# Moving routing work on GpSimd, splitting the projection, pacing scatters and reordering the last combine in a macaron transformer block

**Profiler page.** How to read it: one execution, slowest core, us unless ns; L and a number is a source line. 1 busy time by engine, 2 the same in 40 slices (tenths; PEclk the granted TensorE clock), 3 DMA queues, 4 the chain that set the end, 5 groups by cost and what they waited for, 6 DMA issues and landing times. The chain is left out here.

```text
span 2160.1 us, 64120 instructions
## 1 busy us (share of the span) xinstructions
PE 2029.4 (94%) x22864; PEld 1222.6 (57%) x22865; DVE 1835.5 (85%) x3826; ACT 1361.9 (63%) x3317; POOL 1344.3 (62%) x1961
## 2 busy tenths in 40 slices
PE   8799999779999999999999999999999989999966
PEld 5589999434444444444444444444444438999944
DVE  7887776677999999999999999999999985777644
ACT  5665555486666766666766766766766656555544
POOL 4777775434566596596586586586586574476543
PEclk8899999999999999999999999999999999999989
DMA  5354422482101201201211210110110114232135
GB/s 172 88 138 146 147 83 62 150 259 79 36 2 36 36 21 36 36 25 32 36 32 26 36 39 19 36 43 15 36 46 12 47 40 158 74 98 79 56 99 146
DMA packets 161413, 149.01 MB, mean 69 GB/s; under 512 B 51602, under 2 KB 135698, under 8 KB 160594
## 3 DMA queue, kind: packets, MB, share of 16 engines
q1 hardware_dynamic: 141984, 109.36, 19.8%
q0 software_dynamic: 17280, 35.56, 4.9%
q10 hardware_dynamic: 1874, 0.51, 0.1%
HBM read 86.76 MB, written 62.55 MB: 69 GB/s over the span
## 5 line engine op out<-in xcount | busy, mean ns | idle before, releaser
L1507 PE MATMUL ps_scores<-c_relw,arena_stats 64*64 64x512 f32 x4096 | 959.1, 599 | 0.0
L1958 ACT ACTIVATE arena_probs<-ps_scores,neg_max 128x512 f32<-128x512 f32 x1024 | 697.8, 684 | 406.9 <-DVE neg_max L1843 403.4
L1843 DVE TENSOR_REDUCE neg_max<-ps_scores 128x1 f32<-128x512 f32 x1024 | 655.0, 666 | 39.5 <-PE ps_scores L1507 35.7
L1495 PE MATMUL ps_scores<-arena_rows,arena_stats 64*64 64x512 f32 x2048 | 485.0, 598 | 16.8 <-POOL arena_stats L1433 11.4
L1495 PE MATMUL ps_scores<-c_batch,arena_stats 64*64 64x512 f32 x2048 | 476.7, 598 | 5.5 <-POOL arena_stats L1433 2.6
L1507 PEld LDWEIGHTS ps_scores<-c_relw,arena_stats 64*64 64x64 f32 x4096 | 276.4, 132 | 248.9 <-issue 189.2
L1640 DVE STREAM_TRANSPOSE arena_weights<-arena_probs 128x1024 f32<-128x1024 f32 x256 | 314.2, 1227 | 1.7 <-ACT arena_probs L1958 1.7
L1640 DVE STREAM_TRANSPOSE arena_results<-arena_probs 128x1024 f32<-128x1024 f32 x256 | 314.3, 1228 | 0.0
L1431 POOL TENSOR_TENSOR arena_stats<-c_batch,c_mask 128x128 f32<-128x128 f32 x256 | 121.7, 475 | 233.0 <-PE ps_scores L1507 232.8
L1431 POOL TENSOR_TENSOR arena_stats<-arena_rows,c_mask 128x128 f32<-128x128 f32 x256 | 123.0, 481 | 167.9 <-PE ps_scores L1507 164.9
L1495 PEld LDWEIGHTS ps_scores<-arena_rows,arena_stats 64*64 64x64 f32 x2048 | 131.2, 132 | 124.6 <-issue 84.0
(11 more groups left out here) (321 smaller groups left out, 4150.2 us busy)
## 6 DMA issues: line engine op xcount, KB each, us to landing
qkv_record<-f1c_rec SPq DMA_DIRECT2D x16, 768.0 KB, 3.9
c_batch<-dispatched SPq DMA_DIRECT2D x71, 129.0 KB
arena_rows<-dispatched SPq DMA_DIRECT2D x71, 129.0 KB
c_Os<-expert_out SPq DMA_DIRECT2D x32, 256.0 KB, 3.8
c_batch<-qkv_record SPq DMA_DIRECT2D x32, 256.0 KB
arena_rows<-qkv_record SPq DMA_DIRECT2D x32, 256.0 KB
f1c_Y<-expert_out SPq DMA_DIRECT2D x16, 256.0 KB, 4.3
f2c_Y<-expert_out SPq DMA_DIRECT2D x16, 256.0 KB, 3.4
```

Of the source, the lines that this page charges most:

```text
L1495: m = nc.tensor.matmul(out, SK[n // 2 % NS][p, h, :, :].rearrange("p h a -> p (h a)"), KT[q][p, h, :], start=True, stop=False)
L1507: m = nc.tensor.matmul(out, SR[n // 2 % NS][p, h, :, :].rearrange("p h a -> p (h a)"), R[p, w0:w0 + L], start=False, stop=True)
L1843: reduce_max(nmx[U % NPAIR][:, n % 2:n % 2 + 1], psS[U % NPAIR][n % 2][:], AX, negate=True).then_inc(s_mx, 1)
L1958: nc.scalar.activation(Pr[s][:, n % 2, :], psS[s][n % 2][:], ACT.Exp, bias=nmx[s][:, n % 2:n % 2 + 1], accum_out=rs[:, G % 2, tt:tt + 1]). ...
```

**Old kernel.**

| what | value |
| --- | --- |
| time, median of 3 (lowest to highest) | 2159.97 us (2157.38 to 2162.04) |
| profiled execution, its own time | 2161.87 us |
| profiled execution, span of the trace | 2160.1 us |
| busy: PE, DVE, ACT, POOL | 2029.4, 1835.5, 1361.9, 1344.3 us |
| attention's score tiles | about 520 to 1790 us of the span |
| expert tiles after them | about 1790 to 2069 us |
| last combine (`finish`) | from about 2069 us to the end |

**Reference program.**

```python
def _L0_ffn_ref(x, ...):
    normed = layernorm(x) * ln_gamma + ln_beta
    logits = normed @ router_w.T
    top_v, top_i = top_k(softmax(logits), 2); gates = softmax(top_v)
    for e in range(E):
        out = out + comb[:, e, None] * _swiglu(normed, gate_up_w[e], down_w[e])
    return out + _swiglu(normed, shared_gate_up_w, shared_down_w)
def _L0_attn_ref(x, ...):
    qk = einsum(q, k) / sqrt(8) + einsum(q, rel)      # 512 x 512 for each head and batch
    out = softmax(qk) @ v
    return out @ Wo.T + bo
x = x + 0.5 * _L0_ffn_ref(_layernorm(x), ...)
x = x + _L0_attn_ref(_layernorm(x), ...)
x = x + 0.5 * _L0_ffn_ref(_layernorm(x), ...)
```

**Change tried.** Six edits. The 16 scatters of a pair of batches are issued every fourth tile instead of every second (the pair of batches 12 and 13 keeps every second). The output projection of a batch, four matmuls after tile 28, becomes one matmul after each of tiles 27 to 30; the four transposes after tile 54 become one after each of tiles 52 to 55. The output bias, added to the residual by GpSimd in the middle of each batch of attention, is added by GpSimd in the first combine, once that block is normalized. From the eleventh expert tile on, the scatters of a result also wait for a later tile's gate and up products: 13 tiles later at first, three at the end, and never later than the last. In the last combine the gate and up products get two PSUM banks each, and ScalarE takes the SiLU of the previous block after the next block's normalization. The last batch's half projections keep their places.

```diff
-AT_O, ... = 28, ...
-AT_TURN, ... = 54, ...
+AT_O, ... = 30, ...
+AT_TURN, ... = 55, ...
 # combine, GpSimd, after the root of block s-1
+                if s.on(-2, NB):
+                    wait(pool, (s_C, JT * s.n(-1)))
+                    x = XR[:, bass.ds(JT * s.n(-2), JT), :]
+                    nc.gpsimd.tensor_tensor(x, x, K["bob"][:].unsqueeze(1).broadcast_to([P, JT, D]), ALU.add).then_inc(s_bo, 1)
-            run_steps(pool, 0, NB + 1, 4, NB, emit)
+            run_steps(pool, 0, NB + 2, 4, NB, emit)
+            pool.wait_ge(s_bo, NB)
 # attention, GpSimd
             def result(n):
                 q, y = n % 4, n % YR
+                if n >= HELD:     # 10
+                    pool.wait_ge(x_gu, min(ET, n + 3 + max(0, 10 - (n - HELD) // 6)))
...
-                    if pair_due(n, AT_SEND + 2 * x) is not None:
-                        send(pair_due(n, AT_SEND + 2 * x), x)
+                    for apart in (2, 4):
+                        p = pair_due(n, AT_SEND + apart * x)
+                        if p is not None and apart == (2 if p == EARLY_B // 2 - 1 else 4):
+                            send(p, x)
...
-                    if t == NQ // 2:
-                        x = XR[:, tokens(b), :]
-                        tt(x, x, bob[:].unsqueeze(1).broadcast_to([P, JT, D]), ALU.add).then_inc(s_bob, 1)
 # attention, TensorE
-                if due(n, AT_O) is not None:
-                    project(due(n, AT_O), range(JT), side)
-                if due(n, AT_TURN) is not None:
-                    turn(due(n, AT_TURN), range(JT), side)
+                for j in range(JT):
+                    at, part = AT_O + j - JT + 1, side[:, j * P:(j + 1) * P]
+                    if due(n, at) is not None:
+                        project(due(n, at), j, part)
+                    at = AT_TURN + j - JT + 1
+                    if due(n, at) is not None:
+                        turn(due(n, at), j, part)
 # finish
-        psG, psU = (ps(c, f"{tag}_ps{x}", [P, L]) for x in ("gate", "up"))
+        psG, psU = ([ps(c, f"{tag}_ps{x}{q}", [P, L]) for q in range(2)] for x in ("gate", "up"))
...
-            for s in range(NB):
+            for s in range(NB + 1):
                 if s + 1 < NB:
                     normalize(s + 1)
-                wait(act, (s_tp, s + 1), (s_gu, s - 1))
-                nc.scalar.activation(nT[s % 2][:], psT[s % 2][:], ACT.Identity, bias=bet[:], scale=gam[:]).then_inc(s_nT, 1)
-                wait(act, (s_gu, s + 1), (s_h, s - 1))
-                nc.scalar.activation(sg[s % 2][:], psG[:], ACT.Silu).then_inc(s_sg, 1)
+                if s < NB:
+                    wait(act, (s_tp, s + 1), (s_gu, s - 1))
+                    nc.scalar.activation(nT[s % 2][:], psT[s % 2][:], ACT.Identity, bias=bet[:], scale=gam[:]).then_inc(s_nT, 1)
+                if s >= 1:
+                    b = s - 1
+                    wait(act, (s_gu, b + 1), (s_h, b - 1))
+                    nc.scalar.activation(sg[b % 2][:], psG[b % 2][:], ACT.Silu).then_inc(s_sg, 1)
...
-                    wait(pe, (s_nT, b + 1), (s_sg, b), (s_h, b))
+                    wait(pe, (s_nT, b + 1), (s_sg, b - 1), (s_h, b - 1))
```

More of the change, by code:

```diff
@@ L59 @@
 NA_B = EARLY_B * TOPK * JT * P // TR - E
-AT_O, AT_ADD, AT_STATS, AT_AGGR, AT_ROOT, AT_ROWS, AT_COPY = 28, 38, 38, 40, 50, 48, 52
-AT_TURN, AT_LOGITS, AT_TOP, AT_EXP, AT_PICK, AT_RANK, AT_PLACE, AT_SEND = 54, 58, 62, 63, 64, 82, 86, 96
+AT_O, AT_ADD, AT_STATS, AT_AGGR, AT_ROOT, AT_ROWS, AT_COPY = 30, 38, 38, 40, 50, 48, 52
+AT_TURN, AT_LOGITS, AT_TOP, AT_EXP, AT_PICK, AT_RANK, AT_PLACE, AT_SEND = 55, 58, 62, 63, 64, 82, 86, 96
 class Sems:
@@ L1009, in combine @@
         KC, KA = 2 * JT, 2 * JT
-        s_A, s_rs, s_C, s_tp, s_xT, s_mm, s_f, s_r, s_bk = (
-            S(x) for x in ("stats", "rstd", "normed", "transp", "xT", "qkv", "qkvf", "rec", "scaled"))
+        s_A, s_rs, s_C, s_tp, s_xT, s_mm, s_f, s_r, s_bk, s_bo = (
+            S(x) for x in ("stats", "rstd", "normed", "transp", "xT", "qkv", "qkvf", "rec", "scaled", "biased"))
         wq, wk, wv, bq, bk, bv = (K[k] for k in ("wq", "wk", "wv", "bq", "bk", "bv"))
@@ L1153, in attention @@
     with ExitStack() as c:
-        R, mask, maskp, sel, bob, XR, zero = (K[k] for k in ("relw", "mask", "maskp", "sel", "bob", "XR", "zero"))
+        R, mask, maskp, sel, XR, zero = (K[k] for k in ("relw", "mask", "maskp", "sel", "XR", "zero"))
         rT, w8, erow, tid, lower, tau, trib, onesb, wo, Os, mhalf = (
@@ L1214, in attention @@
         NG2, XR8, YR = TR // P, 8, 24
-        UP, MAP = 16, 40
+        UP, MAP, HELD = 16, 40, 10
         WE = 2 * FF
@@ L1234, in attention @@
                            "wexp", "pv", "recip", "spread", "out_copied", "out"))
-        s_bob = S("bias")
+        s_mo = S("minus_one")
         s_in = [K["s_in0"], S("qkv_in1")]
@@ L1275, in expert @@
             return eng.value_load(tab[0:1, 0, bass.ds(s.n(off), 1)], min_val=0, max_val=E - 1)
-        halves = ((0, 1), (2, 3))
         spare = side[:, TR:L]
@@ L1358, in _ @@
             mq = maskp[:].unsqueeze(1).broadcast_to([P, GT, A8])
-            nc.gpsimd.memset(minus[:], -1.0).then_inc(s_bob, 1)
-            pool.wait_ge(s_bob, 1)
+            nc.gpsimd.memset(minus[:], -1.0).then_inc(s_mo, 1)
+            pool.wait_ge(s_mo, 1)
             def spread(G):
@@ L1371, in norm @@
                 pool.wait_ge(s_ri, G + 1)
-                wait(pool, (s_op, b - 1))
+                wait(pool, (s_op, JT * (b - 1)))
                 tt(OT[b % 2][:, :, g * GT:(g + 1) * GT].rearrange("p a t -> p t a"), ri[:, 0, :, :], ri[:, 1, :, :], ALU.mult
@@ L1376, in add_projected @@
             def add_projected(b):
-                wait(pool, (s_oc, b + 1 if b < LASTB else B + 1), (s_bob, b + 2))
+                wait(pool, (s_oc, b + 1 if b < LASTB else B + 1))
                 x = XR[:, tokens(b), :]
@@ L1449, in _ @@
             root(LASTB)
-            for n in range(1, 10):
+            for n in range(1, HELD):
                 result(n)
@@ L1454, in _ @@
                 send(LASTP, x)
-            for n in range(10, ET):
+            for n in range(HELD, ET):
                 result(n)
@@ L1510, in rel_part, with project, turn @@
                     m.then_inc(s_sc, 1)
-            def project(b, js, out):
+            def project(b, j, out):
                 wait(pe, (s_o, NG * (b + 1)), (s_rc, b // 2), (s_lc, b))
[L1514 to L1523, removed]
+                nc.tensor.matmul(out, OT[b % 2][:].rearrange("p a t -> p (a t)")[:, j * P:(j + 1) * P], wo[:], start=True, stop=True
+                                 ).then_inc(s_op, 1)
+            def turn(b, j, out):
+                wait(pe, (s_nr, JT * b + j + 1), (s_oc, b + 1 if b < LASTB else B + 1))
+                nc.tensor.transpose(out, n0[0][b % NR][:, j, 0:D], ident[:]).then_inc(s_tp, 1)
             def logits(b, out):
@@ L1613, in _ @@
                     pe.wait_ge(s_xf, n + 2)
[L1614 to L1617, removed]
+                for j in range(JT):
+                    part = spare[:, j % 2 * P:j % 2 * P + P]
+                    if n == 1 + j // 2:
+                        project(LASTB, j, part)
+                    if n == 7 + j // 2:
+                        turn(LASTB, j, part)
                 if n == 9:
@@ L1894, in copy_projected @@
             def copy_projected(b, x, cols, of):
-                wait(act, (s_op, b + 1 + x), (s_lg, b))
+                wait(act, (s_op, JT * (b + 1) if b < LASTB else JT * b + 2 * x + 2), (s_lg, b))
                 nc.scalar.activation(mix[:, cols], of, ACT.Copy).then_inc(s_oc, 1)
@@ L1910, in turned @@
             def turned(b, x, cols, of):
-                wait(act, (s_tp, b + 1 + x), (s_xo, b + 1))
+                wait(act, (s_tp, JT * (b + 1) if b < LASTB else JT * b + 2 * x + 2), (s_xo, b + 1))
                 nc.scalar.activation(mix[:, cols], of, ACT.Identity, bias=bet[:], scale=gam[:]).then_inc(s_nT, 1)
@@ L2075, in hidden @@
                 wait(dve, (s_sg, s + 1), (s_dn, s - 1))
-                nc.vector.tensor_tensor(h[s % 2][:], psU[:], sg[s % 2][:], ALU.mult).then_inc(s_h, 1)
+                nc.vector.tensor_tensor(h[s % 2][:], psU[s % 2][:], sg[s % 2][:], ALU.mult).then_inc(s_h, 1)
             def shared(s):
@@ L2119, in _ @@
                     b = s - 1
-                    wait(pe, (s_nT, b + 1), (s_sg, b), (s_h, b))
-                    nc.tensor.matmul(psG[:], sgT[:], nT[b % 2][:], start=True, stop=True)
-                    nc.tensor.matmul(psU[:], suT[:], nT[b % 2][:], start=True, stop=True).then_inc(s_gu, 1)
+                    wait(pe, (s_nT, b + 1), (s_sg, b - 1), (s_h, b - 1))
+                    nc.tensor.matmul(psG[b % 2][:], sgT[:], nT[b % 2][:], start=True, stop=True)
+                    nc.tensor.matmul(psU[b % 2][:], suT[:], nT[b % 2][:], start=True, stop=True).then_inc(s_gu, 1)
                 if s >= 2:
```

**Outcome.** New time over old: 1.0076, so slower.

The changed kernel takes 2175.83 us (median of 8 runs, 2171.88 to 2177.87) where the kernel before takes 2158.53 us (8 runs beside them): ratio 1.0076, 95% interval 1.0065 to 1.0087, so about 17 us slower. The profiled execution after took 2179.86 us, with a span of 2178.0 us.

A forecast was written before the change was run, and what follows sets the result against it. The prediction took VectorE (98% busy) to limit attention's gain, the loads of the experts' rows the last combine, and TensorE the expert tiles. It summed 7 and 5 us off and 3 us on to 2151 us, range 2140 to 2162.

The forecast's parts named there:

- The projection's quarters only cut bursts of the same work: In attention: splitting the output projection into quarters leaves the work the same, so no time was priced for it.
- The bias in the first combine ... nothing added: In the first combine: one more GpSimd pass per block, about 1.3 us, on an engine busy a third of it, costs nothing.
- 7 us off: In attention: scatters at half the rate and the moved bias give GpSimd back its lead, saving 7 of 9.7 us waits.
- The argument that moving the bias helps attention: In attention: a bias no longer falling where scatters begin helps GpSimd regain its lead; no size of its own.
- 3 us added: At the experts' end: eight scatters held until the last gate and up products end some 3 us later.
- 5 us off: In the last combine: reordering hides ScalarE's idle 38.3 us, but loads limit the gain to 5 us.
- The strongest way to slower: Loads alone bound the last combine and VectorE attention; both gains vanish, late scatters cost 6 us: 2166 us.

**Why the prediction was wrong.**

The forecast was 2151 us, 7.5 us faster than the 2158.5 us before; the kernel took 2175.8 us, 17 us slower. Main cause of the outcome: the split of the output projection and the transposes into quarters. With only this split put back into bursts of four the kernel took 2152.6 us in place of 2175.8, and the split alone on the kernel before cost 20.5 us. The second cause is the bias pass in the first combine, 7.5 to 8.3 us. The rest of the change is worth 14 us: without these two it took 2144.3 us.

- **"The projection's quarters only cut bursts of the same work": this step failed, and it alone turned the sign.** The prediction itself said that TensorE is busy 99% of a stretch of attention, and then priced the split by its amount of work, at nothing. On a full TensorE a burst of four projections puts 1.20 us between two groups of score products, a lone one 0.53 us. Read as a fixed part and a part for each matmul, that is about 0.31 us for each break of the score stream (0.53 less (1.20 - 0.53) / 3 = 0.22 for the matmul). For the transposes it is 0.69 us for four and 0.37 us for one. Added up over the places of a batch these steps give about 25 us in 15 batches, an estimate; with bursts attention was 23.4 and 24.5 us shorter than with quarters, and the whole kernels differed by 20.5 to 24.0 us. The score products are 64x64 tiles and the projection is 128x128, so each break also changes the array's shape. The Trainium skill, page "TensorEngine Tiling (Array Packing)", section "Key Properties", says that a change of tiling mode drains the engine; the traces agree that a break costs, but no run here tells the drain from the lone matmul's own latency.
- **"The bias in the first combine ... nothing added", since GpSimd had time to spare there: failed.** I looked at GpSimd's idle share and the place in its order, not at what runs beside it. The pass stopped VectorE: its additions, which read two SBUF operands, went from 343 to 434 ns in the mean, and single ones to 1419 ns, about the length of a pass (1262 to 1379 ns). That put 11.9 us on VectorE and 5.8 us on the stage. With each pass moved beside VectorE's one-operand statistics the additions from `c_Os` were back to at most 352 ns, the stage was 5.9 us shorter, and the time fell by 6.8 us with the same 16 passes, which shows that the overlap costs, not the pass. The Trainium skill, page "SBUF — State Buffer", section "Who interferes with whom", says that a VectorE instruction with two SBUF inputs contends with a GpSimd instruction that reads SBUF, and that the ports which the two share are an exclusive lock; the 1419 ns agree.
- **"7 us off" in attention for scatters at half the rate: right in kind, less than half of what came.** With scatter distance, paced results and the last combine's order alone, attention fell from 1275.6 to 1259.8 us, 15.8 us; of these three only the scatters act there. The 9.7 us of waits for GpSimd that I counted lie within 1100 us. Over the whole stage there were 13.9 us, of which 4.2 us remained, and TensorE's idle time fell by 12.0 us in all, from 22.0 to 10.0; its busy time fell by the other 3.8 us, for which the traces give no cause. I had taken the full VectorE for a limit close by and so cut 9.7 us to 7. The argument that moving the bias helps attention has no support: with the scatters apart, putting it back changed attention by less than 1 us.
- **"3 us added" at the end of the experts by the paced results: right.** The eight scatters held to the end start 1.26 us apart, a little less than the 1.5 us that I took. From the last gate and up product to the last combine's first normalization it took 14.2 to 14.3 us in each kernel with pacing and 11.7 us in both without it.
- **"5 us off" in the last combine: plausible, not settled.** ScalarE's wait for the gate and up products shrank from 38.3 to 11.4 us, but GpSimd's wait for the loads, 44.9 us, stayed at 44.8 us; the prediction had named these loads as the limit. The stage took 87.1 and 90.7 us in the two profiles with the old order, and 83.0 to 87.4 us in the six with the new one; no run isolates it. With the new order VectorE's gated additions there took 22.8 to 28.4 us, against 20.8 and 20.9 us, and TensorE's granted clock was 0.82 to 0.87 in the mean, against 0.91 and 0.95, so part of what the reordering hid may have been lost again.
- **The strongest way to slower that I named**, that loads and VectorE bound the stages so that both gains vanish, isn't what happened: attention did gain, and lost more to breaks of its own stream.

The 2.9 us by which the expert tiles took longer go with TensorE's granted clock. In a like stretch of 80 us of these tiles its mean was 1.00 before (2.4 GHz), 0.96 in the five profiles where the tiles took 2.2 to 3.1 us longer, and 0.98 in the two where they took 1.2 us longer: once, for some microseconds, it fell from 2.4 to 1.2 GHz. One of the five is the kernel with the quarters alone, so the pacing isn't needed for it. TensorE waits 3.5 us for VectorE in that stretch, in the kernel before too, where the clock stayed; why it fell is open.

**What to carry to other kernels.**

On an engine that is full, count the interruptions of its main stream and not only the work: a side job in one burst can be cheaper than the same job in pieces, as it was here by 20 to 24 us. Before work moves to an idle engine, look up what the other engines do in those microseconds and which ports they share: a pass that showed no cost in one stage cost 8 us in another, and next to nothing once it stood beside other instructions. When a change has several parts, price each by its own rows; here parts worth -14, +23 and +8 us hid in one number.

**What the runs showed of the hardware that was not expected.**

- A lone 128x128 f32 projection between 64x64 score products cost TensorE 0.53 us, four in a row 1.20 us; directly behind a group of 128x32 value products a lone one still added about 0.4 us. A lone transpose cost 0.37 us, four in a row 0.69 us.
- A GpSimd pass over 128x512 f32 of 1.3 us held single VectorE additions of two SBUF operands for about its whole length (the longest went from 352 to 1419 ns), while VectorE's statistics of one operand kept their 281 ns when the passes stood beside them.
- TensorE's granted clock fell to 1.2 GHz once more, some 70 us into the expert tiles, in all seven other kernels and not in the kernel before; the tiles took 1.2 to 3.1 us longer.
